# Attention groups: extra items move behind a group's first rows, and row maxima are split by TensorE

### What is the reference?

```python
x = x + lru(layernorm(x))            # diagonal linear recurrence, x is (4, 1024, 128)
z = layernorm(x)
h = z + attention(rmsnorm(z))        # 16 heads of 8, full softmax over 1024 keys
out = x + h + moe(rmsnorm(h))        # 8 experts, the best 2 of each token
```

### What was edited?

Items now stand behind the group's first two row halves and first column on TensorE, and behind the first exponential on ScalarE. The last column of a group is issued behind the last row half. VectorE's split is gone: TensorE turns the high halves of the float32 maxima, read in place as bfloat16, and beside them makes the rest as two accumulated products, the full maxima by the identity and the high halves by minus the identity. The two parts land 32 partitions apart, and four DMAs per job place them instead of two. Since the maxima stay in `nmax` until they are turned, VectorE waits for that before it overwrites them. The product beside the logits, whose result nobody read, is left out. Logits and totals get groups of their own.

```diff
@@ -290,11 +290,11 @@
 
 
         FRONT_STEPS = ("turn_a", "project", "turn_h", "logits", "prefix", "totals")
-        FRONT_AT = {t: ((2 * t + 4, 7), (2 * t + 4, 9), (2 * t + 5, 3), (2 * t + 5, 5), (2 * t + 5, 9), (2 * t + 5, 9))
+        FRONT_AT = {t: ((2 * t + 4, 7), (2 * t + 4, 9), (2 * t + 5, 3), (2 * t + 5, 6), (2 * t + 5, 9), (2 * t + 5, 11))
                     for t in range(4)}
-        FRONT_AT[4] = ((12, 4), (12, 6), (12, 12), (12, 13), (13, 1), (13, 1))
+        FRONT_AT[4] = ((12, 4), (12, 6), (12, 12), (12, 14), (13, 1), (13, 3))
         FRONT_AT[EARLY] = ((QUADS - 1, 12), (QUADS - 1, 13))
-        FRONT_AT[5] = ((12, 14), (13, 0), (13, 8), (13, 10), (13, 14), (13, 14))
+        FRONT_AT[5] = ((12, 15), (13, 0), (13, 8), (13, 11), (13, 14), (13, 15))
         EXTRA = [{} for _ in range(QUADS)]
 
         def put(q, g, *names):
@@ -311,13 +311,13 @@
 
         def col_pos(v, q):
 
-            return 1 + sum(ITEMS[:q]) + v + sum(len(names) for g, names in EXTRA[q].items() if g < v // HQ)
+            return 1 + sum(ITEMS[:q]) + v + sum(len(names) for g, names in EXTRA[q].items() if HQ * g < v)
 
         def item_pos(name, q, t=None):
 
             for g, names in EXTRA[q].items():
                 if (name, t) in names:
-                    return col_pos(4 * g + 3, q) + 1 + names.index((name, t))
+                    return col_pos(4 * g, q) + 1 + names.index((name, t))
 
         def front_pos(name, t):
             return item_pos(name, FRONT_AT[t][FRONT_STEPS.index(name)][0], t)
@@ -410,10 +410,11 @@
             def place_maxima(slot, half):
 
                 for par in range(2):
-                    r = par * ODD
-                    sp.dma_start(
-                        qpack[r:r + MAX_PARTS, slot, half, :, :].rearrange("p a q -> p (a q)"),
-                        mtr[16 * par:16 * par + 16, :]).then_inc(m_placed, 16)
+                    for part in range(MAX_PARTS):
+                        r = par * ODD + part
+                        sp.dma_start(
+                            qpack[r:r + 1, slot, half, :, :].rearrange("p a q -> p (a q)"),
+                            mtr[32 * part + 8 * par:32 * part + 8 * par + 8, :]).then_inc(m_placed, 16)
 
             BATCH_PARTS = 16 * 2 * PARTS * NQ
             save_parts(0)
@@ -544,6 +545,7 @@
                     gp.memset(qpack[r:r + MAX_PARTS, slot, :, :, :], 0.0).then_inc(q_clear, 1)
 
             gp.wait_ge(consts, 13)
+            gp.tensor_scalar(minus16[:, :], ident[:, :], -1.0, None, ALU.mult).then_inc(consts, 1)
             gp.tensor_copy(ident16[:, :], ident[:, :]).then_inc(pads, 1)
             gp.wait_ge(pads, 1)
             for par in range(2):
@@ -959,12 +961,13 @@
                     act.wait_ge(col_full, pos + 1)
                     act.wait_ge(pv_done, UNITS * q + v + 1)
                     act.activation(prob[:, v % RING, :], bank(col_bank(pos)), ACT.Exp).then_inc(col_free, 1)
+                    if v == 4 * g:
+                        for name, t in EXTRA[q].get(g, ()):
+                            col_copy(name, q, t)
+                            if name == "totals":
+                                shares(t)
                 if g == 8:
                     save_o(UNITS * q, 0)
-                for name, t in EXTRA[q].get(g, ()):
-                    col_copy(name, q, t)
-                    if name == "totals":
-                        shares(t)
 
             def save_x(group):
 
@@ -1215,14 +1218,6 @@
             start = count[0]
 
 
-            def split_maxima(half, last_pair, before):
-
-                dve.wait_ge(row_free, last_pair)
-                dve.tensor_copy(mpart[:, :, 0, :, :], nmax[:, half, :, :, :]).then_inc(dve_self, 1)
-                dve.wait_ge(dve_self, before + 1)
-                dve.tensor_tensor(mpart[:, :, 1, :, :], nmax[:, half, :, :, :], mpart[:, :, 0, :, :],
-                                  ALU.subtract).then_inc(m_split, 1)
-
             def finish_o(quad, half, full, o_bank, before):
 
                 dve.wait_ge(row_full, full)
@@ -1236,29 +1231,26 @@
                     by_head(rden[:, :].unsqueeze(2).to_broadcast([P, 4 * HQ, HD])), ALU.mult).then_inc(row_free, 1)
 
 
-            PER_QUAD = 4
+            PER_QUAD = 2
             maxima(0, 7, 0, opening=True)
             split_part(B - 1, 0)
             maxima(7, 10, 0, opening=True)
             split_part(B - 1, 1)
             maxima(10, 16, 0, opening=True)
-            split_maxima(0, 16, start)
             maxima(16, PAIRS - 2, 0, opening=True)
-            start += 1
 
             def dve_quad(i, slot, own, last=False):
                 base = i * (2 * ROW_ITEMS) + slot * ROW_ITEMS
                 quad = 2 * i + slot
                 following = base + ROW_ITEMS
                 maxima(PAIRS - 2, PAIRS, base)
-                split_maxima(1, base + (pair_pos(PAIRS - 1) + 1), own)
                 if not last:
+                    dve.wait_ge(col_full, item_pos("m_next", quad - 1) + 1 if quad else 1)
                     maxima(0, 14, following)
-                    finish_o(quad, 0, base + (O_OWN + 1), row_banks(O_OWN), own + 1)
-                    maxima(14, 16, following)
-                    split_maxima(0, following + (pair_pos(15) + 1), own + 2)
-                    maxima(16, PAIRS - 2, following)
-                    finish_o(quad, 1, following + (O_LATE + 1), row_banks(O_LATE), own + 3)
+                    finish_o(quad, 0, base + (O_OWN + 1), row_banks(O_OWN), own)
+                    dve.wait_ge(col_full, item_pos("m_own", quad) + 1)
+                    maxima(14, PAIRS - 2, following)
+                    finish_o(quad, 1, following + (O_LATE + 1), row_banks(O_LATE), own + 1)
 
             for i in range(QUADS // 2 - 1):
                 own = i * (2 * PER_QUAD) + start
@@ -1636,11 +1627,15 @@
                               start=(kt == 0), stop=(kt == TILES - 1), skip_group_check=True).then_inc(pv_done, 1)
 
             def turn_maxima(job, pos):
-                pe.wait_ge(m_split, job + 1)
+                quad, last = job // 2, (15, PAIRS - 1)[job % 2]
+                pe.wait_ge(row_free, quad * ROW_ITEMS + pair_pos(last, opening=job == 0) + 1)
                 free_col(pos)
-                pe.matmul(ps[0:HQ * 4 * MAX_PARTS, col_bank(pos), 0:P],
-                          mpart[:, :, :, :, :].rearrange("p a b c t -> p (a b c t)"),
-                          ident16[:, :], start=True, stop=True).then_inc(col_full, 1)
+                full = nmax[:, job % 2, :, :, :].rearrange("p a b t -> p (a b t)")
+                high = full.bitcast(BF16).rearrange("p (n two) -> p n two", two=2)[:, :, 1]
+                left = ps[32:32 + 4 * HQ, col_bank(pos), 0:P]
+                pe.matmul(ps[0:4 * HQ, col_bank(pos), 0:P], high, ident16[:, :], start=True, stop=True)
+                pe.matmul(left, full, ident[:, :], start=True, stop=False, skip_group_check=True)
+                pe.matmul(left, high, minus16[:, :], start=False, stop=True, skip_group_check=True).then_inc(col_full, 1)
 
             def front_item(name, t, out, late=False):
 
@@ -1664,9 +1659,6 @@
                     for k in range(4):
                         ins = pe.transpose(out[:, k * P:(k + 1) * P], rows_for(t)[:, k, 0:P], ident[:, :])
                 elif name == "logits":
-                    if not late:
-                        pe.matmul(out[:, HALF // 2:HALF], ident[:, :], flat13[:, 0:HALF // 2],
-                                  start=True, stop=True, skip_group_check=True)
                     for k in range(4):
                         ins = pe.matmul(out[:, k * NE:(k + 1) * NE], h_T[:, k * P:(k + 1) * P], wgate[:, :],
                                         start=(k == 0), stop=True, skip_group_check=True)
@@ -1781,13 +1773,18 @@
                 row(0, 0)
                 score_col(4 * g, q)
                 row(0, 1)
+                for name, t in EXTRA[q].get(g, ()):
+                    if name in ("m_own", "m_next"):
+                        turn_maxima(job + ("m_own", "m_next").index(name) + 1, item_pos(name, q))
+                    else:
+                        col_item(name, t, q)
                 score_col(4 * g + 1, q)
                 score_col(4 * g + 2, q)
                 if not has_next and g >= G0:
                     up(2 * (g - G0))
                 row(1, 0)
+                row(1, 1)
                 score_col(4 * g + 3, q)
-                row(1, 1)
                 if g == 0:
                     if not opening:
                         weigh_values(15, q - 1)
@@ -1804,11 +1801,6 @@
                 if g == 9 and not has_next:
                     pe.wait_ge(x_saved, 3)
                     turn_o(job, O_LAST, X_BANK)
-                for name, t in EXTRA[q].get(g, ()):
-                    if name in ("m_own", "m_next"):
-                        turn_maxima(job + ("m_own", "m_next").index(name) + 1, item_pos(name, q))
-                    else:
-                        col_item(name, t, q)
 
```

(13 more changed lines are left out.)

### What does the profiler show before the change?

How to read it: one execution, slowest core, us unless ns; L and a number is a source line. 1 busy time by engine, 2 the same in 40 slices (tenths; PEclk the granted TensorE clock), 3 DMA queues, 4 the chain that set the end, 5 groups by cost and what they waited for, 6 DMA issues and landing times.

```text
span 1056.6 us, 18290 instructions
## 1 busy us (share of the span) xinstructions
PE 881.9 (83%) x5968; PEld 369.2 (35%) x5968; DVE 856.3 (81%) x1463; ACT 686.8 (65%) x1471; POOL 400.7 (38%) x621
## 2 busy tenths in 40 slices
PE   0277789999999998999899899899898999874782
PEld 0155531222222222222223222223222366774782
DVE  4977889999999988898988998887787766653455
ACT  2624214888888887888888788887677865431451
POOL 7224440001011336045353533635765033447453
PEclk9789996999999999999999999999999999987897
DMA  9997541001011001000110100101010121211245
GB/s 315 387 343 205 138 128 28 19 22 24 10 31 25 9 24 48 12 24 17 37 31 10 44 9 25 51 10 24 29 34 11 36 60 47 60 52 62 68 132 179
DMA packets 60830, 74.34 MB, mean 70 GB/s; under 512 B 9153, under 2 KB 39105, under 8 KB 60353
## 3 DMA queue, kind: packets, MB, share of 16 engines
q1 hardware_dynamic: 53936, 62.93, 20.0%
q0 software_dynamic: 4608, 9.58, 2.7%
q10 hardware_dynamic: 2192, 0.66, 0.3%
HBM read 28.09 MB, written 44.79 MB: 69 GB/s over the span
## 4 chain that ended last, share of the span: by engine, by line
PE 57%; DVE 21%; ACT 9%; issue 6%; another core or an unknown queue 4%; ACTq 1%; DMA 1%; DVEq 0%; SPq 0%
PE ps L1634 21%; DVE nmax L1203 10%; PE ps L1624 10%; PE ps L1522 8%; ACT prob L961 8%; PE ps L1736 6%; PE ps L1752 3%; PE ps L1511 2%; PE ps L1697 2%; PE ps L1498 1%; DMA packs<-by_token 1%; DVE wk L1153 1%; PE ps L1657 1%; ACTq L836 1%
## 5 line engine op out<-in xcount | busy, mean ns | idle before, releaser
L1203 DVE TENSOR_REDUCE nmax<-ps 128x1 f32<-128x1024 f32 x512 | 602.5, 1219 | 57.4 <-PE ps L1522 47.3
L961 ACT ACTIVATE prob<-ps 128x512 f32<-128x512 f32 x1024 | 529.7, 603 | 102.1 <-PE ps L1624 99.2
L1522 PE MATMUL ps<-packs 50*128 50x512 bf16 x1024 | 344.4, 391 | 9.9 <-DVE nmax L1203 5.9
L1624 PE MATMUL ps<-packs 50*128 50x512 bf16 x1024 | 314.0, 386 | 45.1 <-ACT prob L961 24.8
L1634 PE MATMUL ps<-prob,vpad 128*32 128x512 f32 x2048 | 275.9, 611 | 0.0
L1522 PEld LDWEIGHTS ps<-packs 50*128 50x128 bf16 x1024 | 74.9, 94 | 240.8 <-DVE nmax L1203 175.4
L1624 PEld LDWEIGHTS ps<-packs 50*128 50x128 bf16 x1024 | 76.2, 94 | 162.1 <-ACT prob L961 97.1
L810 POOL DMA_INDIRECT by_token<-wk,vall x80 | 79.6, 995 | 121.3 <-DVE wk L1293 67.0
L544 POOL MEMSET packs<- 2x2048 bf16 x32 | 57.5, 1797 | 173.2 <-PE ps L1624 172.0
L1736 PE MATMUL ps<-ws 128*128 128x128 f32 x640 | 92.4, 290 | 15.9 <-ACT ws L974 12.6
L1736 PEld LDWEIGHTS ps<-ws 128*128 128x128 f32 x640 | 83.1, 203 | 23.0 <-ACT ws L974 15.0
(11 more groups left out here) (300 smaller groups left out, 846.0 us busy)
## 6 DMA issues: line engine op xcount, KB each, us to landing
by_expert_rows<-prob SPq DMA_DIRECT2D x4, 5016.0 KB, 36.9
packs<-k_parts SPq DMA_DIRECT2D x32, 192.0 KB, 3.5
packs<-q_parts SPq DMA_DIRECT2D x64, 96.0 KB, 3.0
vall<-by_expert_rows SPq DMA_DIRECT2D x80, 66.0 KB
packs<-by_token SPq DMA_DIRECT2D x8, 512.0 KB
w<-w_t SPq DMA_DIRECT2D x3, 1024.0 KB, 10.7
q_parts<-front SPq DMA_DIRECT2D x16, 192.0 KB, 3.0
k_parts<-front SPq DMA_DIRECT2D x16, 192.0 KB, 3.5
```

What stands on the lines that cost most here:

```text
L961: act.activation(prob[:, v % RING, :], bank(col_bank(pos)), ACT.Exp).then_inc(col_free, 1)
L1203: dve.tensor_reduce(nmax[:, half, par, pair, qt:qt + 1], bank(first, 2), AX_X, ALU.max, negate=True).then_inc(row_free, 1)
L1522: ins = pe.matmul(bank(first + kh), qpack[r:r + ROWS, slot, half, pair, qt * P:(qt + 1) * P], kpack[r:r + ROWS, slot, pair, kh * HALF:(kh ...
L1624: pe.matmul(bank(col_bank(pos)), kpack[r:r + ROWS, slot, head // 2, kt * P:(kt + 1) * P], qpack[r:r + ROWS, slot, half, head // 2, :], sta ...
```

### What were the times without the change?

| what | before |
|---|---|
| time, median of 3 runs | 1061.96 us (1060.67 to 1064.04) |
| the profiled execution, its span | 1058.3 us, 1056.6 us |
| TensorE (PE), VectorE (DVE), ScalarE (ACT) busy | 83%, 81%, 65% |
| row maxima (L1203), 512 reductions | 602.5 us busy, 57.4 us idle before them |
| exponentials (L961), 1024 | 529.7 us busy, 102.1 us idle before them |
| granted TensorE clock, mean | 0.953 |

### What was predicted before the run?

The bound was a 2.41 us loop per group through TensorE and ScalarE, with VectorE nearly as long. Savings of 3 us (VectorE), 3.5 (logits' blocks) and 2 (other front steps) sum to 8.5, giving about 1053 us, range 1044 to 1062.

### What happened to the run time?

Change in run time: +2.8%.

The kernel takes 1090.72 us (median of 10 runs, 1089.67 to 1095.6) where it took 1062.05 us beside it: 1.0275 times as long, 95% interval 1.0252 to 1.0298. The profiled execution has a span of 1088.2 us after 1056.6, and a mean granted clock of 0.941 after 0.953.

The account below looks back on a forecast made before the run.

Parts of the forecast that it names:

- 2 us for all of these together: Front steps other than the logits, the projection among them: moving them was to save 2 us in all.
- the rival: Turned maxima hold ScalarE and the last column 0.3 us each, adding 9 us: 1065 us; chance of slower 0.14.
- The plain group's length: Attention loop, group without extra work: 2.41 us between weighings of values, set by a loop through TensorE and ScalarE.
- VectorE's freed time: Two split operations leave VectorE, about 0.4 us per job; mostly hidden, so a quarter of 12 us counted, 3 us.
- The logits: Group with maxima, unused product and logits: parting the items and dropping the product saves about 0.55 us, 3.5 in six blocks.
- The 0.3 us left for the maxima: Extra time allowed in an attention group for turned maxima, whose ScalarE copy comes before the last column may be written.

### Why was the prediction wrong?

**The outcome and its cause.** Forecast was 1053 us, a gain of some 9; measured were 1090.72, a loss of 2.75%. The main cause is that the totals, moved to a group of their own, cost GpSimd's scatters their pauses. GpSimd sends each block of 512 tokens to the experts by eight scatters, 1.27 us apart if nothing holds it, and waits on columns three apart were to spread them. Before the change one of these waits, or two, still bound in a block and made a pause of 0.6 to 1.6 us. With the totals two groups on, GpSimd arrives 3.6 us later, every wait is already over, and the eight run in one row. Then TensorE, VectorE and ScalarE stand still together, up to 4.0 us at a time, at the end of four quads; of the 31.6 us between the two profiled spans 23.8 lie in these quads and the ones right behind them.

Four small changes show it. With the totals alone put back the changed kernel took 1063.23 us (0.9981 of before). With the totals alone moved, the kernel before took 1091.33 us (1.0233). With waits set later, so that they bind again, and all else as changed, it took 1068.75 us (1.0042), though its last scatters are later than ever. Taking the pauses from the kernel before, with no scatter later, cost 1.27%.

**The step that failed.** The forecast put all front steps but the logits into one term, "2 us for all of these together", and priced them by TensorE and ScalarE alone. GpSimd, which waits for the totals, was not in the sum at all, nor in the rival. That term was about -2 us; the totals in it are worth some +25: 2.33% when they alone are moved. The diff showed the move, and the wait for the totals and the scatters' spaced waits stood in the program.

**The rest of the sum was too large as well.** With the totals back, everything else that was changed is worth 0.19%, and by the interval (0.9955 to 1.0007) 0.45% at most, where the forecast was 0.8%.

**The plain group's length held.** It was read as 2.41 us, a loop through TensorE and ScalarE; it is 2.40 us after, and the free groups between the standstills have not changed. That such a loop sets it no run has tested.

**VectorE's freed time: counted as 3 us, no gain to be seen.** Two small operations per job are gone. The quads 1 to 3, whose only items are two turned maxima each, take 40.75 us after and 40.48 before. So a turn costs 0.13 us more, about 4 us over 31 turns as an estimate, and whatever VectorE gained is inside that.

**The rival was right in kind and half as large.** It said that turned maxima inside the group hold ScalarE and the last column, 0.3 us each, 9 us in all. ScalarE now copies the maxima between the first and the second exponential, and the group went from 2.45 us to 2.66, or by 0.13 us in the quad's sum. It does not explain the loss of 2.75%: the turned maxima are still inside the group in the kernel that takes 1063.23 us.

**The logits: 0.55 us per block forecast, 0.35 measured** (6.28 to 5.93 us for the two groups). The 0.3 us left for the maxima were 0.26; the logits' group was put 0.6 over a plain one and is 0.87 over. The direction was right, and six blocks of it are 2 us; the forecast put 3.5, where six times 0.55 is 3.3.

**A second loss, in quads 13 and 14: 6 us, of which 3.9 are left with the totals back.** Block 5's turn waits there for GpSimd's normalised rows. After the change its group takes 10.6 us, against 7.8 with the totals back, and 3.3 before the change. (Before, quad 13 has a group of 7.3 us two groups on, beside the scatters of block 4, which never had spaced waits.) TensorE's timeline after the change shows the wait, and so does the one of the kernel before with the totals alone moved, where the turn still stands at the end of its group:

```profile
779.83 1.08 PE L1660 MATMUL ps<-ident,wk 128*128 128x128 f32 x4 [5.43 <-POOL wk L670]
```

```profile
780.51 1.09 PE L1665 MATMUL ps<-ident,wk 128*128 128x128 f32 x4 [5.45 <-POOL wk L668]
```

There the two quads lose 5.7 us. So late totals alone make nearly the whole of this loss, wherever in the group the turn stands. With the totals back the turn inside the group still waits 2.67 us, where at the end of the group before the change it did not wait.

**What stays open.** The runs show that eight scatters in a row stall the engines and that pauses of about 0.5 to 1.8 us among them prevent most of it. They do not show what in the chip holds the engines. The next packs' loads are ruled out: moved behind the last scatter, with 6.8 us between them, they changed nothing (1093.28 us), and the DMA engines were 13% busy there in the middle of the standstill. How much lateness adds on top is not settled either. Without pauses the loss was 1.27% with the scatters early and 1.73% with them late, and the two intervals overlap (1.0102 to 1.0152, 1.013 to 1.0217). The 2.33% with the totals moved holds the 5.7 us of quads 13 and 14, some 0.5%, as well.

### What carries over to other kernels?

When a step moves, follow its result to the engine that waits for it, also when that engine, as GpSimd here, is only 38% busy and not on the page's critical chain, and ask which waits behind it bind only because it used to be early. A pace kept by waits on another engine's progress is lost without notice once the paced engine comes late. If a run of transfers needs a pace, tie it to something that moves with it; no run here tried that.

### What did the runs show of the hardware?

**Back-to-back scatters stop engines that have no part in them.** GpSimd's record of one is 0.96 us long and comes every 1.27 us, and for the first two nothing else slows down: from 412 to 415 us after the change TensorE is busy 2.95 us of 3. Then signals come late. The chain of waits, 414 to 428 us (start, us, what):

```profile
419.52 0.60 ACT prob L963
420.12 2.41 another core or an unknown queue
...
422.57 1.50 another core or an unknown queue
...
424.10 0.61 ACT prob L963
```

By the program ScalarE's exponential waits for TensorE alone, and by the trace the product that it needs was issued at 419.43 us; it starts at 424.10. Whether that product or only its signal is late, the trace does not tell, as the ends of matmuls are modelled. VectorE waits in the same way, and its reductions do not get longer (1.22 and 1.23 us). The Trainium skill says (Trainium Architecture — The Big Picture, What this means for kernel authors) that on the engines' side of SBUF only the port that VectorE shares with GpSimd contends. By that rule a scatter could hold up VectorE alone; this trace shows ScalarE held as well, on TensorE's signals, so that port is not a sufficient reading here. The Trainium skill also says (Perfetto Trace Analysis, DMA Instruction — SWDGE (GPSIMD)) that the profiler's end of such an instruction is when its descriptors are written, not when the data has moved. The trace agrees: GpSimd's rows keep their 0.96 us through the standstill, and after the last of them has ended, at 422.07 us, its queue still moves 0.07 MB.

**The standstill costs a second time, through the clock.** The view by windows after the change (us, then busy time of TensorE, its weight loads, VectorE, ScalarE and GpSimd, granted clock, DMA share, GB/s):

```profile
412.00:415.00 3.00, 2.95 (x24) 0.74 (x21) 2.69 (x3) 2.70 (x6) 2.40 (x3) 1.00 0.09 28
...
421.00:424.00 3.00, 0.37 (x2) 0.00 (x0) 0.00 (x0) 0.00 (x0) 2.84 (x3) 0.94 0.83 237
424.00:428.00 4.00, 3.25 (x15) 0.60 (x16) 2.35 (x2) 2.70 (x6) 2.11 (x2) 0.50 0.00 0
...
430.70:434.00 3.30, 3.25 (x26) 1.09 (x24) 2.53 (x3) 2.06 (x4) 0.00 (x0) 1.00 0.00 0
```

TensorE was busy 0.37 us of the three before 424 us, and then has a granted clock of 0.50, which is 1.2 of 2.4 GHz. The weighing in that stretch takes 1.93 us instead of 1.06, and the next quad's first groups are 3.8 and 3.3 us long instead of 2.7 and 2.4. The Trainium skill states the lower clock for an idle TensorE (TensorE: Matmul & The Clock Gate, Part 1: The HAM clock gate (the "warmup" mystery)), and the trace agrees.
